# Two layers on eight cores: the projection starts in pieces, the rotation reads PSUM, and GpSimd splits the weights of all MoE units

## The chip, the cores and the metric

The kernel runs on the 8 cores of one Trainium2 chip, one program for all, without traffic between the cores. The time is device microseconds of the slowest core. A core has TensorE (PE), VectorE (DVE), ScalarE (ACT), GpSimd (POOL), and SyncE (SP), which issues all DMAs here. Span and device time differ: the span runs from the first to the last instruction of a core.

## The reference, cut to what matters

Two pre-norm layers on x of 4 x 256 x 256, in float32:

```python
x = x + _L0_attn_ref(_layernorm(x, axis=-1), ...)
x = x + _L0_ffn_ref(_layernorm(x, axis=-1), ...)
x = x + _L1_attn_ref(_layernorm(x, axis=-1), ...)
x = x + _L1_ffn_ref(_layernorm(x, axis=-1), ...)
```

The first block norms its input again by `rms_norm`, projects q, k, v and a gate of 64 columns, norms q and k by head (16 heads of 16), rotates them (`q * cos + rotate_half(q) * sin`), attends in a window of 64, passes a value-side memory through a two-layer MLP with SiLU, and ends in a gated MLP of 682. The second is an MLP with an expert term. The third is latent attention with 16 heads of 128, the weights of which are multiplied together ("fused") before use. The last is a mixture of 16 experts of 176, six for each token, and a shared expert of 352:

```python
gate_up = jnp.einsum('th,eoh->teo', xf, w1)
act = _silu_and_mul(gate_up)
moe_out = jnp.einsum('te,tei,ehi->th', combine, act, w2)
```

## The kernel before, in words

A core has one half of one batch row: it computes the first three blocks for both tiles of 128 tokens (tile 0 its own, tile 1 the other half), and the last part of the third and the MoE for tile 0 alone. Each engine runs a list written by hand (`tensor`, `scalar`, `vector`, `gpsimd`, `sync`), with semaphore waits between them; `mark` counts up, `at` is what to wait for. The order in each list is the order of execution, so a waiting instruction holds back all that stands behind it on its engine.

**Head.** SyncE issues x of both tiles, the first constants (`sm`), all of `w_qkv` (128 x 1664 floats), the rest of the constants (`sm2`, with the rotation tables and the mask), `w_wo`, and then the other weights in the order of `PIECES`: four `fuse` pieces, `mem`, `ffn` and so on up to `moe0`. TensorE runs nine warm-up matmuls over `ones` (L361), turns the normed input of both tiles (L321, `turn`), waits for `w_qkv` and projects (L370): for each tile 512 columns of q and k into one bank and 320 of v and gate into the next. ScalarE squares q and k (L807), copies them out as `QKf` (L808), and copies v (L811). VectorE sums the squares (L1089), multiplies `QKf` by sine and cosine (L1103, L1107), adds (L1114), brings an inverse root by Newton steps, and writes Q (L1129). Tile 0's Newton steps are on GpSimd. TensorE fills the wait with the products of the fused weights (L341, L354), turns Q and K (L382), and begins the scores (L408, the mask, and L415).

**Middle.** GpSimd sums a bias term `bacc` over the 16 heads (L1456, L1459), which also frees the fused weights' place for `moe1`, then computes the inverse roots of the norms (`rs`, L1411), each of which ScalarE or VectorE uses to scale, and TensorE then turns the result (`NB`, L321).

**MoE.** 18 units (two halves of the shared expert, 16 experts) of 2 x 352 columns of weights. Units 0 and 1 (`WHOLE`) are fp32 matmuls over the whole weights (L736). For the others weights and input are split in a high part, rounded to fp32r, and the remaining low part, and three fp32r products are summed for each of two halves of the rows (L743). `split` (L285 high, L287 low) runs on GpSimd, seven units ahead of the last norm, and on VectorE for units 9, 12 and 15; the parts have seven pairs of buffers.

## Time and profile before

| | us |
|---|---|
| median of 3 runs | 158.04 (157.09 to 158.41) |
| the profiled execution's own time | 157.79 |
| its span, slowest core (6) | 156.0 |
| spans of the cores | 154.1 to 156.0 |
| TensorE busy | 143.9 (92%) |
| VectorE, ScalarE, GpSimd busy | 81.6, 68.4, 70.8 |

In the timeline a row gives start, length, engine, line, operation, output and inputs, count, and in brackets the idle time before it with what ended it. An fp32 matmul shows as two records of two passes each. "PEld" is the load of weights into TensorE. In a stretch the granted clock is the share of full speed that TensorE was allowed: 1.00 is 2.4 GHz, 0.50 is 1.2 GHz.

### The profile page before, as it was taken

The numbers are of one execution on the slowest core, as the hardware profiler recorded it, in microseconds if no ns is written. First come the engines' busy times: TensorE is split into PE (matmuls) and PEld (weight loads), VectorE is DVE, ScalarE is ACT, GpSimd is POOL, SyncE is SP. The second block draws the span as 40 slices with busy tenths as digits, with TensorE's granted clock in tenths as the row PEclk, the third lists the DMA queues.
The fourth block names the chain that finished last, engine by engine and source line by source line (L and its number), as shares of the span: only waits on it lengthen the run. The fifth ranks groups of instructions, "written<-read, shape, count | busy, mean of one in ns | idle before, by whom it ended". The sixth has DMA issues, their size and how long they took to land.

```text
span 156.0 us, 3075 instructions; the slowest of 8 cores (154.1 to 156.0 us)
## 1 busy us (share of the span) xinstructions
PE 143.9 (92%) x1165; PEld 120.1 (77%) x1165; DVE 81.6 (52%) x241; ACT 68.4 (44%) x211; POOL 70.8 (45%) x98
## 2 busy tenths in 40 slices
...
GB/s 79 231 296 290 337 323 355 333 311 340 328 209 258 286 275 0 0 4 0 0 71 316 271 362 95 303 4 2 0 0 0 4 0 0 0 4 0 0 0 34
DMA packets 4622, 22.31 MB, mean 143 GB/s; under 512 B 640, under 2 KB 1152, under 8 KB 2944
## 3 DMA queue, kind: packets, MB, share of 16 engines
...
q8 instruction: 9, 0.15, 0.3%
q14 instruction: 5, 0.04, 0.1%
HBM read 21.99 MB, written 0.13 MB: 142 GB/s over the span
## 4 chain that ended last, share of the span: by engine, by line
PE 76%; DVE 9%; ACT 5%; DMA 5%; issue 2%; SPq 1%; POOL 0%; ACTq 0%
PE ps L743 10%; PE ps L528 7%; PE ps L763 7%; PE ps L370 5%; PE ps L465 5%; DMA w_qkv<-in_w 5%; PE ps L473 4%; PE ps L537 3%; PE ps L685 3%; PE ps L691 3%; PE ps L415 3%; PE ps L664 3%; PE ps L650 3%; PE ps L628 2%; PE ps L424 2%
## 5 line engine op out<-in xcount | busy, mean ns | idle before, releaser
L1411 POOL TENSOR_TENSOR rs<-ve,negh 128x1 f32<-128x1 f32 x11 | 6.6, 607 | 48.6 <-DVE ve L1041 27.0
L1005 ACT ACTIVATE SG<-ps 128x176 f32<-128x176 f32 x18 | 5.7, 317 | 16.1 <-PE ps L743 16.0
L763 PE MATMUL ps<-fuse_place,QT 128*128 128x256 f32 (+1 forms) x50 | 12.2, 381 | 0.1
L1459 POOL TENSOR_TENSOR bacc<-bacc,btmp 128x256 f32<-128x256 f32 x15 | 11.3, 753 | 1.3
L1398 DVE SCALAR_TENSOR_TENSOR rope_place<-SG,cw,ps 128x176 f32<-128x176 f32 x16 | 6.1, 393 | 10.8 <-ACT SG L1005 10.8
L528 PEld LDWEIGHTS ps<-HT,mlp_place 128*128 128x128 f32 x96 | 11.0, 192 | 0.1
L528 PE MATMUL ps<-HT,mlp_place 128*128 128x128 f32 x96 | 11.0, 275 | 0.0
L370 PE MATMUL ps<-w_qkv,HT 128*128 128x512 f32 (+1 forms) x16 | 8.5, 706 | 2.3 <-DMA w_qkv<-in_w 2.3
L972 ACT ACTIVATE P<-ps,l1m 128x256 f32<-128x256 f32 x16 | 7.4, 469 | 6.7 <-DVE l1m L1330 6.6
L763 PEld LDWEIGHTS ps<-fuse_place,QT 128*128 128x128 f32 (+1 forms) x50 | 9.0, 190 | 1.4 <-ACT QT L1020 0.5
L854 ACT ACTIVATE P<-ps,mx 128x128 f32<-128x128 f32 x32 | 9.5, 437 | 1.0 <-DVE mx L1169 1.0
L370 PEld LDWEIGHTS ps<-w_qkv,HT 128*128 128x128 f32 x16 | 4.2, 268 | 6.4 <-issue 3.6
L1456 POOL TENSOR_SCALAR btmp<-fuse_place 128x256 f32<-128x256 f32 x15 | 8.1, 538 | 0.2
L1169 DVE TENSOR_REDUCE mx<-ps 128x4 f32<-128x512 f32 x8 | 5.2, 686 | 5.2 <-PE ps L415 5.2
L465 PE MATMUL ps<-MEMT,mlp_place 128*128 128x128 f32 x64 | 7.7, 277 | 0.1
L465 PEld LDWEIGHTS ps<-MEMT,mlp_place 128*128 128x128 f32 x64 | 7.5, 192 | 0.3 <-ACT MEMT L873 0.2
L341 PEld LDWEIGHTS ps<-fuse_place 128*128 128x128 f32 (+1 forms) x64 | 6.0, 165 | 0.5 <-issue 0.4
L341 PE MATMUL ps<-fuse_place 128*128 128x65 f32 (+1 forms) x64 | 6.2, 245 | 0.0
L664 PE MATMUL ps<-SM,P 128*128 128x128 f32 x32 | 4.9, 277 | 1.0 <-ACT P L972 1.0
L1326 DVE TENSOR_REDUCE l1m<-ps 128x2 f32<-128x512 f32 x8 | 5.4, 678 | 0.7 <-PE ps L650 0.7
L691 PE MATMUL ps<-NTW,UT 128*128 128x256 f32 x16 | 5.1, 398 | 0.7 <-DVE UT L1342 0.7
L861 ACT COPY PTd<-ps 128x512 f32<-128x512 f32 x8 | 5.2, 650 | 1.2 <-PE ps L424 1.2
...
## 6 DMA issues: line engine op xcount, KB each, us to landing
fuse_place<-in_w SPq DMA_DIRECT2D x4, 1158.0 KB, 16.0
mlp_place<-in_w SPq DMA_DIRECT2D x4, 1056.0 KB, 13.3
...
w_moe<-in_w SPq DMA_DIRECT2D x1, 1056.0 KB, 18.3
fuse_place<-in_w SPq DMA_DIRECT2D x1, 1056.0 KB, 6.6
```

What stands on the lines that cost most here:

```text
L341: p = x.matmul(bank[fuse_bank[j]][0:QROWS[k], k * 130 + i * 65:k * 130 + i * 65 + 65], uq[:, k * 128:k * 128 + QROWS[k]], uk, start=True, ...
L370: p = x.matmul(bank[b][:, 0:n], HT[:, k, t * 128:t * 128 + 128], W["qkv"][:, k * 832 + o:k * 832 + o + n], start=k == 0, stop=k == 1)
L465: p = x.matmul(bank[2 + s][:, i * 128:i * 128 + 128], mem_w(j, k), MEMT[:, k, t * 128:t * 128 + 128], start=k == 0, stop=k == 1)
L528: p = x.matmul(bank[b + which][:, i * 128:i * 128 + 128], ffn_w(j, which, k), HT[:, k, t * 128:t * 128 + 128], start=k == 0, stop=k == 1)
L664: p = x.transpose(bank[4 + j % 2][:, s * 128:s * 128 + 128], PB[j % 3][:, i, kc * 128:kc * 128 + 128], ident)
L691: x.matmul(bank[2][:, 0:256], UT[j % 2][:, :], NTW[:, j, :], start=False, stop=j == 7, skip_group_check=True).then_inc(*mark("l1o", j))
L743: p = x.matmul(b, HTP[i][:, k, :], part(u)[j][:, k * 2 * EXP_HID:(k + 1) * 2 * EXP_HID], start=k == 0 and n == 0, stop=k == 1 and n == 2)
L763: p = x.matmul(bank[2][:, 0:256], HMT[g % 2][0:n, i * 128:i * 128 + 128], moe_down(c)[0:n, :], start=c == 0, stop=c == MOE_CHUNKS - 1, ski ...
L854: p = x.activation(P[u % 3][:, i, :], bank[u % 4][:, i * KEYS:(i + 1) * KEYS], ACT.Exp, bias=mx[:, u, i:i + 1], scale=-1.0)
L972: p = x.activation(PB[j % 3][:, i, :], bank[l1_score_bank[j % 3]][:, i * 256:i * 256 + 256], ACT.Exp, bias=l1m[:, j, 4 + i:5 + i], scale=- ...
L1456: x.tensor_scalar(to[:, :], wo, bv, 1.0, ALU.mult, ALU.mult).then_inc(*mark("bt"))
L1459: x.tensor_tensor(bacc[:, :], bacc[:, :], to[:, :], ALU.add).then_inc(*mark("bt"))
```

## The change

1. DMAs: x of tile 0, `sm`, x of tile 1, then the 512 columns of q and k (`w_qk`), the rotation tables (`sm2`), the 320 columns of v and gate (`w_vg`). The mask and what stands behind it (`sm3`) come after `fuse2`, `w_wo` after `fuse3`.
2. TensorE: eleven warm-ups, turn of tile 0, six more warm-ups, the first product of tile 0, turn of tile 1, then the other products.
3. Sines and cosines read q and k in PSUM; `QKf` is gone. The normed inputs `XN` are computed between the row minima of the attention; `gq` is computed by ScalarE.
4. All 18 units are split, by GpSimd alone. The low part is written over the unit's own weights, the high parts have 14 buffers. Units 0 to 2 are split ahead of the first block's rsqrts, 3 to 5 between them, 6 to 13 after the third block's latents, and 14 to 17 once the experts' shares (`cw`) are there. The three products of a unit come in the order high by high, high by low, low by high.

TensorE's list at the start. Before (L321 the turns, L370 the projection):

```order
L361 MATMUL ps<-ones 128x128 x9
L321 MATMUL ps<-SM,NB 128x128 x4
L370 MATMUL ps<-w_qkv,HT 128x512 x2
L370 MATMUL ps<-w_qkv,HT 128x320 x2
L370 MATMUL ps<-w_qkv,HT 128x512 x2
L370 MATMUL ps<-w_qkv,HT 128x320 x2
```

Now (L362 the warm-ups, L372 the projection):

```order
L362 MATMUL ps<-ones 128x128 x11
L321 MATMUL ps<-SM,NB 128x128 x2
L362 MATMUL ps<-ones 128x128 x6
L372 MATMUL ps<-w_qkv,HT 128x512 x2
L321 MATMUL ps<-SM,NB 128x128 x2
L372 MATMUL ps<-w_qkv,HT 128x320 x2
L372 MATMUL ps<-w_qkv,HT 128x512 x2
L372 MATMUL ps<-w_qkv,HT 128x320 x2
```

The turn of tile 1 has moved behind the first product, and eight warm-ups have been added, six of them behind the turn of tile 0.

GpSimd's list from the last step of `bacc` on. Before (L1411 the rsqrts, L1464 the residual sum, L285 and L287 the splits):

```order
L1459 TENSOR_TENSOR bacc<-bacc,btmp 128x256
L1411 TENSOR_TENSOR rs<-ve,negh 128x1
L1464 TENSOR_TENSOR X<-X 128x256
L1411 TENSOR_TENSOR rs<-ve,negh 128x1
L1464 TENSOR_TENSOR X<-X 128x256
L1411 TENSOR_TENSOR rs<-ve,negh 128x1 x4
L1469 TENSOR_TENSOR X<-X,SM 128x256
L285 TENSOR_SCALAR part0hi<-w_moe 128x704
L287 TENSOR_TENSOR part0lo<-w_moe,part0hi 128x704
```

Now (L1441 the rsqrts, L1498 the residual sum, L1435 and L1437 the splits):

```order
L1489 TENSOR_TENSOR bacc<-bacc,btmp 128x256
L1435 TENSOR_SCALAR high<-moe_place 128x704
L1437 TENSOR_TENSOR moe_low<-moe_place,high 128x704
L1435 TENSOR_SCALAR high<-moe_place 128x704
L1437 TENSOR_TENSOR moe_low<-moe_place,high 128x704
L1435 TENSOR_SCALAR high<-moe_place 128x704
L1437 TENSOR_TENSOR moe_low<-moe_place,high 128x704
L1441 TENSOR_TENSOR rs<-ve,negh 128x1
L1498 TENSOR_TENSOR X<-X 128x256
L1435 TENSOR_SCALAR high<-fuse_place 128x704
L1437 TENSOR_TENSOR fuse_low<-fuse_place,high 128x704
L1435 TENSOR_SCALAR high<-fuse_place 128x704
```

Three splits have moved ahead of the first rsqrt, and two, the first of which is seen here, ahead of the second.

The diff, cut to its core:

```diff
 RSQRT_BITS = 1597463007.0
...
-WHOLE = 2
-SPLIT_BEFORE = 7
-VECTOR_SPLITS = (9, 12, 15)
-WARM_UP = 9
+HIGH_SLOTS = 14
+WARM_UP = (11, 6)
...
-PIECES = [("qkv", 2 * (3 * D + GATE_HID)), ("wo", 2 * D)]
+PIECES = [("qkv", 2 * (3 * D + GATE_HID))]
 PIECES += [(f"fuse{i}", 4 * FUSE_N) for i in range(4)]
+PIECES += [("wo", 2 * D)]
 PIECES += [(f"mem{i}", 2 * 512) for i in range(4)]
 PIECES += [(f"ffn{i}", 2 * 768) for i in range(3)]
...
-    fuse_place = sb("fuse_place", [128, HEADS * FUSE_N])
-    mlp_place = sb("mlp_place", [128, 8 * 512 + 6 * 768])
+    raw = ExitStack()
+    fuse_place = sb("fuse_place", [128, HEADS * FUSE_N], of=raw)
+    mlp_place = sb("mlp_place", [128, 8 * 512 + 6 * 768], of=raw)
+    moe0_place = sb("moe0_place", [128, MOE_N], of=raw)
+    raw.close()
+
+    fuse_low = sb("fuse_low", [128, HEADS * FUSE_N], R32)
+    mlp_low = sb("mlp_low", [128, 8 * 512 + 6 * 768], R32)
+    moe0_low = sb("moe0_low", [128, MOE_N], R32)
...
+    HIGH = [sb(f"high{i}", [128, 4 * EXP_HID], R32) for i in range(6)]
     QH = sb("QH", [128, L1H // 2, 2, TILE], R32)
-
-    SPLITS = 7
-    PARTS = [[sb(f"part{i}{n}", [128, 4 * EXP_HID], R32) for n in ("hi", "lo")] for i in range(SPLITS)]
+    HIGH += [sb(f"high{i}", [128, 4 * EXP_HID], R32) for i in range(6, HIGH_SLOTS)]
 
...
-    def split(e, x, kind, u):
-
-        e.wait_ge(*at(f"w_moe{u // 3}"))
-        if u >= WHOLE + SPLITS:
-            e.wait_ge(*at("moeg", u - SPLITS))
-        hi, lo = part(u)
-        x.tensor_scalar(hi[:, :], unit_w(u), 1.0, 0.0, ALU.mult, ALU.add).then_inc(*mark(kind))
-        e.wait_ge(*now(kind))
-        x.tensor_tensor(lo[:, :], unit_w(u), hi[:, :].bitcast(F32), ALU.subtract).then_inc(*mark(kind))
-        S.value["split", u] = now(kind)
+
+        return HIGH[u % HIGH_SLOTS][:, :], unit_low(u)
+
+    def unit_low(u):
+        low, o = (moe0_low, 0) if u < 3 else (fuse_low, 0) if u < 6 else (mlp_low, (u // 3 - 2) * MOE_N)
+        return low[:, o + u % 3 * 4 * EXP_HID:o + (u % 3 + 1) * 4 * EXP_HID]
 
...
         e.wait_ge(*at("ones"))
-        for _ in range(WARM_UP):
-            x.matmul(bank[7][:, 0:128], ones[:, :], ones[:, :], start=True, stop=True)
+        def keep_warm(n):
+            for _ in range(n):
+                x.matmul(bank[0][:, 0:128], ones[:, :], ones[:, :], start=True, stop=True)
+
+        keep_warm(WARM_UP[0])
         e.wait_ge(*at("sm"))
-        for t in range(NT):
-            turn(0, t)
-        e.wait_ge(*at("w_qkv"))
-        for t in range(NT):
+        turn(0, 0)
+        keep_warm(WARM_UP[1])
+
+        def project(t, o, n, b):
             turned(0, t)
-            for o, n, b in ((0, 512, 2 * t), (512, 320, 2 * t + 1)):
-                for k in range(2):
-                    p = x.matmul(bank[b][:, 0:n], HT[:, k, t * 128:t * 128 + 128], W["qkv"][:, k * 832 + o:k * 832 + o + n],
-                                 start=k == 0, stop=k == 1)
-                p.then_inc(*mark("proj", t, b % 2))
+            for k in range(2):
+                p = x.matmul(bank[b][:, 0:n], HT[:, k, t * 128:t * 128 + 128], W["qkv"][:, k * 832 + o:k * 832 + o + n],
+                             start=k == 0, stop=k == 1)
+            p.then_inc(*mark("proj", t, b % 2))
+
+        e.wait_ge(*at("w_qk"))
+        project(0, 0, QK_N, 0)
+        turn(0, 1)
+        e.wait_ge(*at("w_vg"))
+        project(0, QK_N, D + GATE_HID, 1)
+        project(1, 0, QK_N, 2)
+        project(1, QK_N, D + GATE_HID, 3)
 
...
-            if u < WHOLE:
+            e.wait_ge(*at("split", u))
+            for n, (i, j) in enumerate(((0, 0), (0, 1), (1, 0))):
+                if i:
+                    e.wait_ge(*at("htlo"))
+                else:
+                    e.wait_ge(*at("hthi"))
                 for k in range(2):
-                    p = x.matmul(b, HT[:, k, 0:128], moe_w(u, k), start=k == 0, stop=k == 1)
-            else:
-
-                e.wait_ge(*at("htlo"))
-                e.wait_ge(*at("split", u))
-                for k in range(2):
-                    for n, (i, j) in enumerate(((0, 0), (0, 1), (1, 0))):
-                        p = x.matmul(b, HTP[i][:, k, :], part(u)[j][:, k * 2 * EXP_HID:(k + 1) * 2 * EXP_HID],
-                                     start=k == 0 and n == 0, stop=k == 1 and n == 2)
+                    p = x.matmul(b, HTP[i][:, k, :], part(u)[j][:, k * 2 * EXP_HID:(k + 1) * 2 * EXP_HID],
+                                 start=k == 0 and n == 0, stop=k == 1 and n == 2)
             p.then_inc(*mark("moeg", u))
...
         x.copy(identb[:, :], ident)
-        for t in range(NT):
-            turn_copy(0, t, small("nw")[:, 0:1])
-        e.wait_ge(*at("sm2"))
-        x.activation(MB[:, :, :].rearrange("p t k -> p (t k)"), small("mask"), ACT.Copy, scale=-1.0).then_inc(*mark("maskb"))
-        for t in range(NT):
-            pa, pv = bank[2 * t], bank[2 * t + 1]
+        turn_copy(0, 0, small("nw")[:, 0:1])
+
+        def squared(t):
             e.wait_ge(*at("proj", t, 0))
-            x.activation(SQ[t][:, :], pa[:, :], ACT.Square).then_inc(*mark("sq", t))
-            x.copy(QKf[t][:, :], pa[:, :]).then_inc(*mark("qkf", t))
+            x.activation(SQ[t][:, :], bank[2 * t][:, :], ACT.Square).then_inc(*mark("sq", t))
+
+        def values(t):
+            pv = bank[2 * t + 1]
             e.wait_ge(*at("proj", t, 1))
             x.activation(gth[:, t, :], pv[:, 256:320], ACT.Tanh, scale=0.5).then_inc(*mark("gth", t))
             x.copy(VK[t][:, :, 0:16], pv[:, 0:256].rearrange("p (h d) -> p h d", d=16)).then_inc(*mark("v", t))
+
+        squared(0)
+        turn_copy(0, 1, small("nw")[:, 0:1])
+        values(0)
+        squared(1)
+        values(1)
 
...
         fuse(4)
+        e.wait_ge(*at("sm3"))
+        x.activation(MB[:, :, :].rearrange("p t k -> p (t k)"), small("mask"), ACT.Copy, scale=-1.0).then_inc(*mark("maskb"))
         heads_turned(1)
         fuse(5)
+        dk = small("dk")
+        e.wait_ge(*at("gt"))
         for t in range(NT):
-
-            e.wait_ge(*at("gq"))
+            x.activation(gq[:, t:t + 1], gt[:, t:t + 1], ACT.Identity, bias=dk[:, t:t + 1], scale=dk[:, t:t + 1]).then_inc(
+                *mark("gq", t))
+        for t in range(NT):
+
+            e.wait_ge(*at("gq", t))
             e.wait_ge(*at("q2", t))
...
-        for t in range(NT):
+            if t:
+                e.wait_ge(*at("sm"))
+                turn_copy(0, 0, small("nw")[:, 1:2])
             normalize(0, t)
-        for t in range(NT):
-            turn_copy(0, t, small("nw")[:, 1:2])
 
...
-        for t in range(NT):
+        e.wait_ge(*now("tab"))
+        turn_copy(0, 1, small("nw")[:, 1:2])
+
+        def inputs_normed(t):
             e.wait_ge(*at("rs", 5, t))
             x.tensor_scalar(XN[:, t, :], X[:, t, :], mv[:, 0, t, 0:1], rs[:, 5, t:t + 1], ALU.subtract, ALU.mult).then_inc(*mark("xn", t))
-        e.wait_ge(*now("tab"))
 
...
         keys_turned(0)
         keys_turned(1)
-        e.wait_ge(*at("gt"))
-        x.scalar_tensor_tensor(out=gq[:, :], in0=gt[:, :], scalar=1.0, in1=small("dk"), op0=ALU.add, op1=ALU.mult).then_inc(*mark("gq"))
 
         def least(u):
...
         weighed(2)
+        inputs_normed(0)
         least(7)
         weighed(3)
+        inputs_normed(1)
         weighed(4)
 
...
-            if u + 6 in VECTOR_SPLITS:
-                split(e, x, "splitV", u + 6)
...
+        def split(u):
+
+            e.wait_ge(*at(f"w_moe{u // 3}"))
+            if u >= HIGH_SLOTS:
+                e.wait_ge(*at("moeg", u - HIGH_SLOTS))
+            high, low = part(u)
+            x.tensor_scalar(high, unit_w(u), 1.0, 0.0, ALU.mult, ALU.add).then_inc(*mark("high"))
+            e.wait_ge(*now("high"))
+            x.tensor_tensor(low, unit_w(u), high.bitcast(F32), ALU.subtract).then_inc(*mark("split", u))
 
         def rsqrt(L, t):
...
+        e.wait_ge(*at("tqk", 1, 0))
+        e.wait_ge(*at("vk", 1))
+        for u in range(3):
+            split(u)
         for t in range(NT):
             rsqrt(1, t)
             e.wait_ge(*at("x1", t))
             x.tensor_tensor(X[:, t, :], X[:, t, :], X1[:, t, :], ALU.add).then_inc(*mark("xs", t))
+            e.wait_ge(*at("weigh", 7))
+            for u in ((3, 4), (5,))[t]:
+                split(u)
         for L in (2, 3):
             for t in range(NT):
                 rsqrt(L, t)
         e.wait_ge(*at("nb", 3, 0))
+        e.wait_ge(*at("sm3"))
         x.tensor_tensor(X[:, 0, :], X[:, 0, :], small("bo"), ALU.add).then_inc(*mark("xb"))
 
         e.wait_ge(*at("ckvt", 1))
-        units = [u for u in range(WHOLE, UNITS) if u not in VECTOR_SPLITS]
-        for u in units[:SPLIT_BEFORE]:
-            split(e, x, "splitP", u)
+        for u in range(6, HIGH_SLOTS):
+            split(u)
         rsqrt(4, 0)
-        for u in units[SPLIT_BEFORE:]:
-            split(e, x, "splitP", u)
+        e.wait_ge(*at("cw"))
+        for u in range(HIGH_SLOTS, UNITS):
+            split(u)
 
     def sync(x_):
         e = Waits(x_)
-        for t in range(NT):
-            x_.dma_start(X[:, t, :], xv[:, t, :]).then_inc(*mark(f"xin{t}", by=16))
+        x_.dma_start(X[:, 0, :], xv[:, 0, :]).then_inc(*mark("xin0", by=16))
         x_.dma_start(SM[:, 0:SM_EARLY], sm[:, 0:SM_EARLY]).then_inc(*mark("sm", by=16))
-        x_.dma_start(W["qkv"], w[128 * W_OFF["qkv"]:128 * (W_OFF["qkv"] + SIZE["qkv"])].rearrange("(p n) -> p n", p=128)).then_inc(
-            *mark("w_qkv", by=16))
-        x_.dma_start(SM[:, SM_EARLY:SM_N], sm[:, SM_EARLY:SM_N]).then_inc(*mark("sm2", by=16))
+        x_.dma_start(X[:, 1, :], xv[:, 1, :]).then_inc(*mark("xin1", by=16))
+        qkv = w[128 * W_OFF["qkv"]:128 * (W_OFF["qkv"] + SIZE["qkv"])].rearrange("(p k n) -> p k n", p=128, k=2)
+        qkv_to = W["qkv"].rearrange("p (k n) -> p k n", k=2)
+        x_.dma_start(qkv_to[:, :, 0:QK_N], qkv[:, :, 0:QK_N]).then_inc(*mark("w_qk", by=16))
+        x_.dma_start(SM[:, SM_EARLY:SM_LATE], sm[:, SM_EARLY:SM_LATE]).then_inc(*mark("sm2", by=16))
...
@@ -1497,6 +1537,8 @@
                 e.wait_ge(*at("ffny", 1, 1))
             x_.dma_start(W[name], w[128 * W_OFF[name]:128 * (W_OFF[name] + n)].rearrange("(p n) -> p n", p=128)).then_inc(
                 *mark("w_" + name, by=16))
+            if name == "fuse2":
+                x_.dma_start(SM[:, SM_LATE:SM_N], sm[:, SM_LATE:SM_N]).then_inc(*mark("sm3", by=16))
         e.wait_ge(*at("st"))
         x_.dma_start(out, X1[:, 0, :]).then_inc(*mark("out", by=16))
         e.wait_ge(*at("out"))
```

## Rows read from the trace of the kernel before

**Rows 1.** Spans and granted clock of the cores, from the list of cores.

```profile
core 3: 154.1 us, clock 0.989
core 6: 156.0 us, clock 0.978
```

**Rows 2.** The chain of waits of core 6; start us, us, what.

```profile
2.09 7.03 DMA w_qkv<-in_w
...
16.65 0.61 ACT rope_place L807
...
25.10 1.11 DVE Q L1129
...
28.16 0.59 PE ps L408 x2
```

**Rows 3.** Timeline of core 3, start of the scores; start us, us, engine, instruction.

```profile
26.44 0.59 PE L408 MATMUL ps<-MB,identb 128*128 128x512 bf16 x2 [0.18 <-ACT QT L824]
```

**Rows 4.** Core 6 in stretches; length, TensorE busy, granted clock, DMA share, GB/s.

```profile
7.00:8.00 1.00, 0.00 (x0) 0.88 1.05 265
...
14.00:15.00 1.00, 1.00 (x4) 0.71 0.89 287
...
24.80:26.20 1.40, 0.00 (x0) 1.00 0.90 329
...
30.00:45.00 15.00, 14.88 (x252) 1.00 1.00 327
```

**Rows 5.** Timeline of core 6, weight loads of the projection.

```profile
11.03 0.34 PEld L370 LDWEIGHTS ps<-w_qkv,HT 128*128 128x128 f32 x1 [0.52 <-issue]
...
11.88 0.34 PEld L370 LDWEIGHTS ps<-w_qkv,HT 128*128 128x128 f32 x1 [0.52 <-issue]
...
15.16 0.19 PEld L370 LDWEIGHTS ps<-w_qkv,HT 128*128 128x128 f32 x1 [0.24 <-issue]
...
15.59 0.19 PEld L370 LDWEIGHTS ps<-w_qkv,HT 128*128 128x128 f32 x1 [0.24 <-issue]
```

**Rows 6.** Timeline of core 6, VectorE's first reduction of the head.

```profile
13.68 0.69 DVE L1089 TENSOR_REDUCE ss<-rope_place 128x32 f32<-128x512 f32 x1 [2.35 <-ACT rope_place L807]
```

**Rows 7.** DMAs of core 6 issued at 3.51: KB, us from issue to landing.

```profile
fuse_place<-in_w SPq DMA_DIRECT2D x1, 1158.0 KB, 12.5
```

**Rows 8.** Timeline of core 6, the rsqrts on GpSimd and the turn behind the first.

```profile
56.51 1.03 POOL L1411 TENSOR_TENSOR rs<-ve,negh 128x1 f32<-128x1 f32 x1 [11.41 <-DVE ve L1219]
...
58.24 0.38 PE L321 MATMUL ps<-SM,NB 128*128 128x128 f32 x2
...
64.62 0.55 POOL L1411 TENSOR_TENSOR rs<-ve,negh 128x1 f32<-128x1 f32 x1 [6.38 <-DVE ve L1219]
...
118.72 0.55 POOL L1411 TENSOR_TENSOR rs<-ve,negh 128x1 f32<-128x1 f32 x1 [7.30 <-DVE ve L1041]
```

**Rows 9.** Timeline of core 6, DMA issues of SyncE.

```profile
28.08 1.49 SPq L1498 DMA_DIRECT2D w_moe<-in_w  x1
...
45.19 1.28 SPq L1498 DMA_DIRECT2D fuse_place<-in_w  x3
```

**Rows 10.** DMAs of core 6, the one issued at 28.08: KB, us to landing.

```profile
w_moe<-in_w SPq DMA_DIRECT2D x1, 1056.0 KB, 18.3
```

**Rows 11.** Core 3, issue of the same load, and us to landing.

```profile
27.63 1.13 SPq L1498 DMA_DIRECT2D w_moe<-in_w  x1
...
w_moe<-in_w SPq DMA_DIRECT2D x1, 1056.0 KB, 19.4
```

**Rows 12.** Splits of core 6 by tile; ns of one min/median/max, first and last start.

```profile
L285 POOL TENSOR_SCALAR part5hi<-mlp_place x2: 781/920/1060, 106.3 to 135.1; 128x704 fp32r<-128x704 f32 x2
...
L287 POOL TENSOR_TENSOR part5lo<-mlp_place,part5hi x2: 1694/1954/2214, 107.2 to 136.2; 128x704 fp32r<-128x704 f32 x2
```

**Rows 13.** The chain of waits of core 6, start of the MoE.

```profile
121.37 2.46 PE ps L736 x8
...
123.83 2.91 PE ps L743 x18
```

More of the change, by code:

```diff
@@ L51 @@
 SM_EARLY = SM_OFF["cos"][0]
+SM_LATE = SM_OFF["mask"][0]
+QK_N = 2 * D
 QROWS = (128, QC + 1 - 128)
 FUSE_N = (QC + 1) + (KVC + 1) + KVC + 1 + D
-PIECES = [("qkv", 2 * (3 * D + GATE_HID)), ("wo", 2 * D)]
+PIECES = [("qkv", 2 * (3 * D + GATE_HID))]
 PIECES += [(f"fuse{i}", 4 * FUSE_N) for i in range(4)]
+PIECES += [("wo", 2 * D)]
 PIECES += [(f"mem{i}", 2 * 512) for i in range(4)]
@@ L144, in program @@
             W[name] = moe_down_place[:, i * 8 * D:i * 8 * D + n]
+        elif name == "moe0":
+            W[name] = moe0_place[:, :]
         elif name == "moe1":
@@ L175, in program @@
     rope_place = sb("rope_place", [128, max(NT * 3 * 512, MOE_HID)])
-    SQ, QKf, QC_ = ([rope_place[:, (NT * i + t) * 512:(NT * i + t + 1) * 512] for t in range(NT)] for i in range(3))
+    SQ, QC_ = ([rope_place[:, (NT * i + t) * 512:(NT * i + t + 1) * 512] for t in range(NT)] for i in range(2))
     ss = sb("ss", [128, NT, 32])
@@ L227, in program @@
     Q2 = [sb(f"Q2_{t}", [128, 2 * HEADS, 2 * DH], of=early) for t in range(NT)]
+    W["qkv"] = sb("w_qkv", [128, SIZE["qkv"]], of=early)[:, :]
+    VK = [sb(f"VK{t}", [128, HEADS, VKW], of=early) for t in range(NT)]
     for name, n in PIECES:
@@ L232, in program @@
     XN = sb("XN", [128, NT, D], of=early)
-    VK = [sb(f"VK{t}", [128, HEADS, VKW], of=early) for t in range(NT)]
     AV = sb("AV", [128, NT, D], of=early)
@@ L267, in ffn_w @@
         return W[f"ffn{j // 2}"][:, o:o + 128]
-    def moe_w(e, k):
-        o = e % 3 * 4 * EXP_HID + k * 2 * EXP_HID
-        return W[f"moe{e // 3}"][:, o:o + 2 * EXP_HID]
     def unit_w(u):
@@ L1097, in sines @@
         def sines(t):
-            e.wait_ge(*at("qkf", t))
-            q4 = QKf[t][:, :].rearrange("p (s h d) -> p s h d", s=2, d=16)
+            q4 = bank[2 * t].rearrange("p (s h d) -> p s h d", s=2, d=16)
             o4 = SQ[t][:, :].rearrange("p (s h d) -> p s h d", s=2, d=16)
@@ L1107, in cosines @@
             x.tensor_tensor(QC_[t][:, :].rearrange("p (s h d) -> p s h d", s=2, d=16),
-                            QKf[t][:, :].rearrange("p (s h d) -> p s h d", s=2, d=16),
+                            bank[2 * t].rearrange("p (s h d) -> p s h d", s=2, d=16),
                             CT[:, t, :, :].unsqueeze(2).to_broadcast([128, 2, 16, 16]), ALU.mult).then_inc(*mark("cos", t))
```

2 lines of the change are left out of this document (1 added, 1 removed).

## The prediction

> **What bounds the kernel now.** I read the spans of the cores first, then the chain of waits, then the head in stretches of one microsecond, then GpSimd's timeline and the landings of the DMAs. The profiled execution took 157.79 us; its slowest core is core 6 with a span of 156.0, so 1.8 us lie around the span [rows 1]. The median of the runs is 158.04, 0.25 above this execution; I sum against 157.79 and do not correct for it.
>
> The chain on core 6 starts with the load of `w_qkv`, which lands at 9.11; TensorE projects, ScalarE squares the first bank of the second tile, then VectorE works nearly without a gap until Q of the second tile is written at 26.2, TensorE turns it, and the attention scores start at 28.16 [rows 2]. From there on TensorE carries most of the chain. Two cores show how stiff that rest is: scores start at 28.16 on core 6 and at 26.44 on core 3, the spans are 156.0 and 154.1, so from the scores to the end it is 127.8 and 127.7 us [rows 1 to 3]. What is won ahead of the scores thus reaches the end, unless something behind them does not move along.
>
> **Head.** `w_qkv` is 832 KB. The change loads its 512 KB for q and k as a DMA of its own; the 320 KB (0.33 MB) that come later would take 1.26 us at the 265 GB/s between 7 and 8 us [rows 4], so the first projection can start at about 7.85. The clock weighs as much: its granted share falls to 0.50 late in that microsecond and is back at 1.00 at about 14.6 [rows 4]. Weight loads in the projection follow each other by 0.85 us at the low level (1.2 GHz) and by 0.43 at the high one (2.4 GHz), one for each pass of 512 columns [rows 5]. The first product, two 512-column matmuls of two passes each, is 3.41 us low or 1.71 high. Ahead of the fall TensorE had nothing to do from 6.9 to 9.16. Now it has eleven warm-up matmuls instead of nine, the transposes of tile 0, and six more (1.3 us at the high level): it idles about 1 us, from 6.8 to 7.85. Between 24.8 and 26.2 it idled 1.4 us and the clock stayed at 1.00 [rows 4]. I take it that the clock holds.
>
> VectorE then starts on tile 0 at 7.85 + 1.71 + 0.65, the square of 0.61 [rows 2] with its hand-over, so 10.2; its copy of the turned second tile, now in front, costs about 0.1, so 10.3 to 10.4. Before it was 13.68 [rows 6]: **3.3 us** earlier, or 1.6 with the clock low. VectorE's 12.5 us from there to Q hardly change. Sines and cosines now read PSUM; a reduction of 512 elements out of SBUF takes 0.69 [rows 6] and the ones out of PSUM behind the scores the same, so I take zero, with +0.4 as upper bound (six reads by 0.06). ScalarE's two copies QKf vanish, but they stood beside VectorE's reductions and free nothing. The normed inputs move from ahead of the projection, where VectorE idled, to between the row minima of the attention, where it waits for scores: nothing, at worst their 0.7. `gq` goes to ScalarE as two small activations of 0.2, in front of VK, where ScalarE waits for the first minimum anyway.
>
> Next late in the head would be the fused weights. `fuse0`, issued at 3.51, landed 12.5 us later [rows 7], at 16.0; with `wo` and the late constants (0.56 MB, 1.8 us) now behind it that is about 14.2, where the projections end (13.7) and half a microsecond of waiting does not reach VectorE. `fuse2` and the mask behind it come 1.7 us earlier too and are needed at 21 and 24, which they meet by my count with little to spare. Scores start at 28.16 - 3.3 = 24.9.
>
> **GpSimd, where gain is given back.** GpSimd was idle from 45.1 on and took the rsqrt of the first tile at 56.51 (`rs`, 1.03); ScalarE scaled with it, and TensorE turned the result at 58.24, straight behind the work it had. That is 1.73 us from the start of `rs` to TensorE [rows 8]. The change puts the splits of units 0, 1 and 2 ahead of that rsqrt. They wait for `w_moe0`, and this DMA does not move: the same 13.3 MB stand up to its end in both versions, and the DMA engines' share was 1.00 with 327 GB/s from 30 to 45 us [rows 4]. Issued at 28.08 [rows 9] it landed 18.3 us later [rows 10], at 46.4; on core 3 it was 27.63 + 19.4 = 47.0 [rows 11]. A split is 0.78 for the high part and 1.69 for the low one with 0.04 between them [rows 12], 2.51 us. Three take 7.5, so GpSimd reaches the rsqrt at 54.0 on core 6 and at 54.5 on a core like core 3, and TensorE turns at 55.7 to 56.3. Without the splits it would be 58.24 - 3.3 = 54.9. So of 3.3 us on core 6 only **2.0 to 2.5** pass this point, and the cores are drawn together there, since they hang on the load and not on their heads. ScalarE's next SiLU, queued behind its scaling, adds up to 0.2.
>
> The other splits have room. Units 3 and 4 (5.0 us) run from 55.8 to 60.8, the second rsqrt is wanted at 64.62 - 2.3 = 62.3. Units 6 to 13 take 20.1 us from about 91.5, so until 111.6, and the last rsqrt is wanted at 118.72 - 2.3 = 116.4 [rows 8]. Units 14 to 17 follow it and take 10 to 13 us, done before TensorE comes to unit 14. VectorE loses three splits in the MoE, where it was not on the chain: nothing.
>
> **MoE start.** Units 0 and 1 were whole fp32 matmuls, 2.46 us on the chain. They become twelve fp32r matmuls, of which 18 took 2.91 [rows 13]: 1.94. **0.5 us** less.
>
> **Sum** on the slowest core: turned at 56.3 (a core with a late load), from there to the end 156.0 - 58.24 = 97.8, minus 0.5, plus 0.1 for the SiLU, plus 1.8 around the span: 155.5; with a load in the middle, 46.5, it is 155.0. I take **155.3 us**.
>
> A rule speaks against the change: the Trainium skill, "SBUF — State Buffer", section "SBUF: two separate sides", says that GpSimd and VectorE share one port pair as an exclusive lock, and that a VectorE instruction with two SBUF inputs holds it against GpSimd for its whole length. By it the splits, which now run beside the memory MLP's products on VectorE, would wait for each of these. By it alone the sum would be about that of rival (c). The trace agrees as far as it goes: beside VectorE's own splits, GpSimd's took up to 1.06 and 2.21 [rows 12].
>
> **Rivals.** (a) *The clock falls all the same.* For it: it fell on core 6 and, by the mean of 0.989, on core 3 [rows 1]; against it: the idle time halves. Scores at 26.5, TensorE would turn at 56.6, hardly later than the load lets it: 155.6. Chance 0.15. (b) *GpSimd does not bind*, because `w_moe0` lands 1.5 us earlier or the splits are quicker: the head's gain arrives whole, 24.9 + 127.8 - 0.5 + 1.8 = 154.0. Chance 0.12. (c) *The splits stretch* beside VectorE. At 1.06 + 2.21 + 0.04 three take 9.9 us instead of 7.5: 157.7. Chance 0.13. (d) *Slower: `w_moe0` lands later.* Until now the DMA engines had nothing behind it; `moe1` waited for `bacc` until 45.19 [rows 9]. With `bacc` done at about 42, 3.2 MB more are queued while it is under way. If they share the engines with it, it lands later, and everything behind the rsqrt with it, one for one. From a landing at 51.4 on, 4.4 us later, the kernel is slower by over 1%; with 51.6 it takes 159.9. Against it: the loads landed in the order of their issue. Chance 0.05. (e) *The rotation or the fused weights cost a microsecond more than allowed*: up to 1.1 us of it hides in the wait for the rsqrt: 155.5. Chance 0.05. The forecast as told has 0.50.
>
> **Range and chances.** Below, (b) at 154.0 less 0.2 for a luckier load: 153.8. Above, the bounds of the load (0.5), the SiLU and the normed inputs reach 156.8, and (c) 157.7, of which I take in the larger part: 157.4. A measurement of this kernel tells about 1%, 1.6 us, from no change: faster is under 156.46, slower above 159.62. Faster are the forecast with 0.47 of its 0.50, (a) 0.12, (b) 0.12 and (e) 0.03: 0.74. Slower are (d) and a remainder: 0.06. The rest, 0.20, is the same.
>
> **What would show it.** Granted clock 1.00 from 6 to 14 us and weight loads of the projection 0.43 apart. VectorE's first reduction at 10.3, scores at 24.9. GpSimd's first split starts at 46 to 47, when `w_moe0` lands, `rs` behind the third split at 54.0 to 54.5, and TensorE has a gap of 0.8 to 1.5 us ahead of the transposes of the second norm, put down to ScalarE's NB. If that gap is missing, it was (b); if single splits take over 3 us, (c); if the first split starts after 48, (d). The first two units of the MoE take 1.9 us. The prediction fails if TensorE waits in the head for fused weights for longer than a microsecond, or if from scores to end it is not 128 to 129 us.

## The result and the profile after

The changed kernel takes 158.71 us (median of 20 runs, 158.00 at the lowest), the kernel before 157.88 (20 runs, 156.86 to 158.56). The ratio is 1.0058, with a 95% interval of 1.0034 to 1.0082: no change by the 1% bound, by a small but measured amount to the slow side. 155.3 was forecast and 157.4 was the upper end of the range. In some executions the cores of one die run longer at a lower clock than the others; all ratios here leave such runs out (five of these 20). The profiled execution took 158.17. Its cores:

```profile
core 0: 154.5 us, clock 1.000
core 1: 156.1 us, clock 0.989
core 2: 154.1 us, clock 1.000
core 3: 156.4 us, clock 0.989
core 4: 153.8 us, clock 1.000
core 5: 156.0 us, clock 0.989
core 6: 154.1 us, clock 1.000
core 7: 154.8 us, clock 0.999
```

In the kernel before seven cores had a mean clock of 0.975 to 0.989. Only core 7 showed 1.000, and there the record misleads: its weight loads at 10.37, 11.22 and 12.08 us stand 0.85 apart, the low level's distance. Now there are two groups: five cores end at 153.8 to 154.8, and cores 1, 3 and 5, with 0.989, end at 156.0 to 156.4. The slowest core sets the time. What follows is read on core 3, with core 0 as its counterpart.

**The head came as forecast** in this execution. TensorE at the start of core 3 (start, length, instruction, idle time before and its releaser), then VectorE:

```profile
6.24 1.50 PE L362 MATMUL ps<-ones 128*128 128x128 f32 x12
8.52 1.98 PE L372 MATMUL ps<-w_qkv,HT 128*128 128x512 f32 x4 [0.77 <-DMA w_qkv<-in_w]
...
11.17 0.69 DVE L1111 TENSOR_REDUCE ss<-rope_place 128x32 f32<-128x512 f32 x1
```

The six added warm-ups close the idle time to 0.77 us, and the first product takes 1.98 from its first start to its last end. The reduction that stood at 13.68 [rows 6] is at 11.17 here and at 10.22 on core 6, where the load landed earlier. Scores start at 24.80 on core 3 and at 23.87 to 24.80 on all, against 26.44 to 28.16 before.

**The chain of waits** of core 3 (start, length, what), from SyncE's last issue ahead of the scores to the start of the memory MLP's second product:

```profile
27.88 20.20 DMA moe_place<-in_w
48.23 0.79 POOL high L1435
49.09 1.67 POOL moe_low L1437
50.77 0.76 POOL high L1435
51.60 1.91 POOL moe_low L1437
53.51 0.74 POOL high L1435
54.34 1.98 POOL moe_low L1437
...
57.44 0.69 PE ps L321 x2
58.13 4.84 PE ps L483 x16
62.97 5.36 PE ps L538 x48
```

The chain no longer runs through the head at all. Up to 57.4 us it is the load of `w_moe0` and three splits: GpSimd binds. The wait as TensorE and ScalarE show it:

```profile
54.04 1.03 PE L493 MATMUL ps<-w_wo,ATT 128*128 128x256 f32 x4
57.44 0.69 PE L321 MATMUL ps<-SM,NB 128*128 128x128 f32 x2 [2.37 <-ACT NB L908]
...
56.88 0.51 ACT L908 ACTIVATE NB<-X,rs 128x256 f32<-128x256 f32 x1 [3.82 <-POOL rs L1441]
```

TensorE runs out of work at 55.1 and has a gap of 2.4 us, where 0.8 to 1.5 was forecast. On the eight cores the gap is 2.36 to 2.91 and the turn starts at 56.5 to 57.5. From the start of the scores to the end it is 129.8 to 131.8 us on the eight cores, where the prediction called itself failed outside 128 to 129.

**What the gap does to the clock** stands in the stretches around it. Busy time of PE, PEld, DVE, ACT and POOL with the number of instructions, then the granted clock, the DMA engines' share and GB/s. Core 3:

```profile
54.00:56.00 2.00, 1.07 (x6) 0.62 (x5) 0.79 (x1) 0.00 (x0) 1.92 (x2) 1.00 0.56 229
56.00:58.00 2.00, 0.56 (x3) 0.56 (x4) 0.10 (x1) 0.99 (x2) 2.00 (x4) 0.85 0.03 12
58.00:60.00 2.00, 2.00 (x6) 1.61 (x6) 1.08 (x2) 0.37 (x1) 1.92 (x2) 0.50 0.00 0
60.00:62.00 2.00, 2.00 (x9) 1.68 (x8) 0.00 (x0) 0.00 (x0) 1.92 (x3) 0.80 0.00 0
62.00:64.00 2.00, 2.00 (x16) 1.90 (x15) 0.55 (x2) 0.39 (x1) 0.84 (x1) 1.00 0.00 0
```

And core 0, with the same gap of 2.36:

```profile
56.00:58.00 2.00, 0.79 (x5) 0.74 (x6) 0.52 (x2) 1.30 (x3) 2.00 (x3) 1.00 0.03 12
58.00:60.00 2.00, 2.00 (x11) 1.77 (x10) 0.86 (x2) 0.06 (x1) 1.92 (x2) 1.00 0.00 0
60.00:62.00 2.00, 2.00 (x16) 1.87 (x15) 0.42 (x1) 0.38 (x1) 1.92 (x3) 1.00 0.00 0
```

From 58 to 60 core 0 gets through 11 matmuls at 1.00 and core 3 through 6 at 0.50 (1.2 GHz), both fully busy. From the turn to the end it is 156.4 - 57.44 = 98.96 us on core 3, 98.64 on core 1, 98.94 on core 5, but 97.3 on core 0 and 97.2 on core 6. **The fall costs about 1.6 us** on a core that it strikes. Of the other runs only spans and mean clocks are recorded, and they say that a fall is the common case: of the 120 core spans in the 15 runs compared, 79 have a mean clock below 0.993 and a median of 156.1, and 41 lie above it with 154.4. In each of the 15 runs the slowest core is one of the 79. In three of them it has a clock of 0.978, a span of 157.9 or 158.0 and a time of 159.7 to 159.8: twice the loss of a core at 0.989. Where it lost the second half no trace shows. This is a part of what lies between the profiled 158.17 and the median of 158.71.

### The profile page after: what moved, and what is told of

Same layout as the page of the kernel before. It is cut to its first block, busy times and chain, and to the rows that moved or that the text cites. A ratio compares the mean times of both kernels' runs of the same rounds, so it can differ in the third digit from the quotient of the medians.

```text
span 156.4 us, 3122 instructions; the slowest of 8 cores (153.8 to 156.4 us)
## 1 busy us (share of the span) xinstructions
PE 145.1 (93%) x1185; PEld 123.1 (79%) x1185; DVE 74.3 (47%) x234; ACT 67.8 (43%) x211; POOL 80.1 (51%) x108
## 4 chain that ended last, share of the span: by engine, by line
PE 54%; SPq 17%; DMA 13%; POOL 6%; DVE 4%; ACT 3%; issue 2%; ACTq 0%; POOLq 0%
SPq L1538 14%; DMA moe_place<-in_w 13%; PE ps L751 11%; PE ps L538 7%; PE ps L771 7%; POOL moe_low L1437 4%; PE ps L547 3%; PE ps L483 3%; PE ps L695 3%; PE ps L701 3%; PE ps L674 3%; PE ps L660 3%; PE ps L638 2%; PE ps L762 2%; POOL high L1435 1%
## 5 line engine op out<-in xcount | busy, mean ns | idle before, releaser
L1441 POOL TENSOR_TENSOR rs<-ve,negh 128x1 f32<-128x1 f32 x11 | 6.0, 553 | 29.4 <-DVE ve L1061 22.1
L1437 POOL TENSOR_TENSOR mlp_low<-mlp_place,high 128x704 fp32r<-128x704 f32 x12 | 20.3, 1688 | 1.0
L1435 POOL TENSOR_SCALAR high<-mlp_place 128x704 fp32r<-128x704 f32 x12 | 9.4, 781 | 9.7 <-PE ps L617 5.3
L751 PE MATMUL ps<-high,HThi 128*128 128x352 f32 x36 | 10.0, 358 | 0.0
L751 PE MATMUL ps<-high,HTlo 128*128 128x352 f32 x36 | 8.8, 325 | 0.0
L362 PE MATMUL ps<-ones 128*128 128x128 f32 x34 | 6.6, 374 | 1.0 <-POOL ones L1444 1.0
L483 PE MATMUL ps<-mlp_place,KT 128*128 128x256 f32 x24 | 7.1, 450 | 0.0
L362 PEld LDWEIGHTS ps<-ones 128*128 128x128 f32 x34 | 6.2, 284 | 1.0 <-POOL ones L1444 1.0
## 6 DMA issues: line engine op xcount, KB each, us to landing
mlp_place<-in_w SPq DMA_DIRECT2D x3, 768.0 KB, 24.8
```

What stands on the lines that cost most here:

```text
L362: x.matmul(bank[0][:, 0:128], ones[:, :], ones[:, :], start=True, stop=True)
L483: p = x.matmul(bank[4 + t][:, 0:256], HB[2 * t + s][:, i * 128:i * 128 + 128], W[f"mem{j // 2}"][:, j % 2 * 512 + 256:j % 2 * 512 + 512], ...
L751: p = x.matmul(b, HTP[i][:, k, :], part(u)[j][:, k * 2 * EXP_HID:(k + 1) * 2 * EXP_HID], start=k == 0 and n == 0, stop=k == 1 and n == 2)
L1435: x.tensor_scalar(high, unit_w(u), 1.0, 0.0, ALU.mult, ALU.add).then_inc(*mark("high"))
L1437: x.tensor_tensor(low, unit_w(u), high.bitcast(F32), ALU.subtract).then_inc(*mark("split", u))
```

## Experiments

The first four ran in one round, where the kernel before took 158.18, and the last four in a second round, where it took 159.56. In the second round every traced kernel has stretches with a granted clock of 0.81 although TensorE is busy (last section); what made the rounds differ is not known. Ratios are to the kernel before in the same round.

### Splits 0 to 5 behind the rsqrts

```diff
-        for u in range(3):
-            split(u)
         for t in range(NT):
             rsqrt(1, t)
...
-            for u in ((3, 4), (5,))[t]:
+            for u in ((0, 1), (2, 3))[t]:
                 split(u)
         for L in (2, 3):
             for t in range(NT):
                 rsqrt(L, t)
+                if L == 2 and t == 0:
+                    split(4)
+                    split(5)
```

> The change, with the splits of units 0 to 5 moved behind the rsqrts: 0 and 1 after the first rsqrt of the first block, 2 and 3 after the second, 4 and 5 after the first of the next block. Theory A (GpSimd's order behind the late load costs 2.4 to 2.9 us of idle TensorE, and the clock's fall in that gap 1.7 us more): TensorE turns the second norm's first tile at 54 to 55 without a gap over 0.3, the clock stays at 1.00 from 54 to 64, and the kernel takes 153.5 to 154.5. Rival B (the time lies in what the splits do, beside VectorE or as fp32r products, wherever they stand): 156.5 or more.

154.36 us (153.98 to 154.99), ratio **0.9772** [0.9707, 0.9836]: faster, with 2% inside the interval. GpSimd, then TensorE, of core 0:

```profile
53.32 0.97 POOL L1441 TENSOR_TENSOR rs<-ve,negh 128x1 f32<-128x1 f32 x1 [10.97 <-DVE ve L1240]
54.27 0.72 POOL L1496 TENSOR_TENSOR X<-X 128x256 f32<-128x256 f32 x1
54.96 0.78 POOL L1435 TENSOR_SCALAR high<-moe_place 128x704 fp32r<-128x704 f32 x1
...
54.13 1.03 PE L493 MATMUL ps<-w_wo,ATT 128*128 128x256 f32 x4
55.00 0.38 PE L321 MATMUL ps<-SM,NB 128*128 128x128 f32 x2
```

The rsqrt waits for VectorE alone, the turn follows the product ahead of it without a gap, the clock is 1.00 on all eight cores and the spans are 151.2 to 152.2. The place of the first six splits in GpSimd's list, three of which stood ahead of the first rsqrt, is the whole distance from 158.7 to 154.4. This version, called the first version below, beats both kernels.

### The head's changes alone

The kernel before, with the loads in pieces, the warm-ups, the order of the turns and the rotation from PSUM, but with its own splits and its own places for them:

```diff
-WARM_UP = 9
+WARM_UP = (11, 6)
...
+        x_.dma_start(qkv_to[:, :, 0:QK_N], qkv[:, :, 0:QK_N]).then_inc(*mark("w_qk", by=16))
```

> The kernel before with the head of the change alone: DMAs in pieces, warm-ups, rotation out of PSUM, normed inputs later, gq on ScalarE; the splits and the MoE as before (units 0 and 1 whole). Theory A: scores at 24.3 to 24.9, then the 127.7 us of before, so 152.1 to 152.7 for the span and 154.0 to 154.5 for the kernel. Rival F (part of the loss is in the head, such as the normed inputs or late weights): over 155.

154.45 us (154.24 to 154.64), ratio **0.9773** [0.9714, 0.9832]: nearly the whole gain of the first version is the head's. Scores start at 23.56 to 25.04, and from there to the end it is 152.3 - 24.56 = 127.7 on core 0 and 152.8 - 25.04 = 127.8 on core 3, as in [rows 1 to 3]. With all units split (the first version) it is 152.2 - 24.92 = 127.3 on core 0 and 151.2 - 23.87 = 127.3 on core 6, so 0.4 us less. The chain of core 0 of the first version has most of it at the start of the MoE:

```profile
118.10 5.04 PE ps L751 x30
```

These are the first five units, where [rows 13] have 2.46 + 2.91 = 5.37 for them: 0.33 us. The MoE's gain is there in the traces, smaller than the 0.5 forecast and too small for the runs' times.

### Ten more matmuls in the gap

```diff
+        e.wait_ge(*at("wn", 7))
+        for _ in range(10):
+            x.matmul(bank[7][:, 0:128], ones[:, :], ones[:, :], start=True, stop=True)
         turn(1, 0)
         mem_down(1, 0)
```

> The change, with ten more matmuls over ones (2.2 us at 2.4 GHz) in front of the transposes of the second norm's first tile, where TensorE idles 2.4 to 2.9 us on ScalarE's NB. Theory A: the transposes still come at 56.5 to 57.5, but the clock stays at 1.00 on all cores behind them, no core is at 156 any more, spans are 153.8 to 155.2 and the kernel takes 156.5 to 157.0. Rival C (the lower clock on three cores is not what makes them slowest): 158 to 159 as before.

156.96 us (156.36 to 161.58), ratio **0.9921** [0.9885, 0.9957]. The turn is where it was, 56.6 to 57.6 on seven cores, so the first rsqrt binds as before; what changed is the clock. Core 4:

```profile
56.00:58.00 2.00, 1.64 (x14) 1.45 (x14) 0.55 (x1) 0.99 (x2) 1.98 (x3) 1.00 0.02 8
58.00:60.00 2.00, 2.00 (x11) 1.75 (x10) 1.18 (x2) 0.37 (x1) 1.92 (x2) 1.00 0.00 0
```

Of 72 core spans in nine runs 3 have a clock below 0.993, where the change had 79 of 120. Useless work in the gap is worth 1.4% of the change's time, 2.1 us. That separates the two losses: the late turn stays, the clock's part is gone. From the turn to the end it is 97.2 to 97.3 us on all eight cores.

One of the 3 is core 5 of the trace, and its clock fell in the head: 0.50 from 20 to 22 us, after TensorE had been busy 1.35 and 1.30 us in the two stretches of 2 us before. Its scores start at 26.11 instead of 23.9 to 24.7. So the head's waits are not free of this risk either.

### The later loads held back

SyncE issues `moe1` and what follows only when `w_moe0` has landed:

```diff
                 e.wait_ge(*at("fuse", 5))
                 e.wait_ge(*at("bacc"))
+                e.wait_ge(*at("w_moe0"))
```

> The change, with SyncE waiting for the landing of w_moe0 before it issues moe1, so that nothing is queued behind w_moe0. Theory D (w_moe0 landed 1.4 us later than before because moe1 and the down weights were issued at 42 and shared the DMA engines with it): the first split starts at 46.3 to 47.1 instead of 47.4 to 48.5, TensorE turns at 55.5 to 56.3, the clock falls on fewer cores, 155.5 to 157. Rival E (the load is later for another reason, as the DMAs in smaller pieces at the head): the first split stays at 47.4 to 48.5 and the time at 158 to 159.

Ratio 0.9961 [0.9916, 1.0005] from six of its twelve runs, the lowest at 156.9: no difference from the kernel before is shown, and about 1% less than the change's 1.0058. Its trace is read on cores 0 to 5, as cores 6 and 7 have 0.81 from 62 us on (last section). Core 3:

```profile
47.33 0.78 POOL L1435 TENSOR_SCALAR high<-moe_place 128x704 fp32r<-128x704 f32 x1 [5.37 <-DMA moe_place<-in_w]
...
55.33 0.95 POOL L1441 TENSOR_TENSOR rs<-ve,negh 128x1 f32<-128x1 f32 x1 [0.28 <-DVE ve L1240]
```

The first split starts at 46.7 to 47.3 instead of 47.4 to 48.5. In the mean of all eight cores `w_moe0` lands at 46.9 instead of 47.8, and in the three experiments above, where nothing held the later loads back, at 47.4 to 47.5. So 0.5 to 0.9 us of the late landing came from the transfers behind it, of 1.3 in all (46.5 in the kernel before). Three splits from there still end later than the rsqrt was wanted, VectorE's last step ahead of it is late too (0.28 of waiting, see the fifth experiment), TensorE's gap is 1.6 to 2.4, and on cores 0 and 4 the clock fell again (0.989; 155.6 and 155.2 against 153.7 to 154.2). So the queue is a part of the cause of the gap and not the larger one.

### The splits alone, with the head of before

The second experiment reversed: old head, the change's splits in the change's places.

```diff
+        for u in range(3):
+            split(u)
         for t in range(NT):
             rsqrt(1, t)
```

> The kernel before with the splits of the change alone: all 18 units on GpSimd in the places of the change, head as before. Theory A: GpSimd reaches the first rsqrt when w_moe0 has landed (46.4 to 47) and three splits are done, 54.1 to 55, before VectorE's 55 to 56.4 on most cores, so TensorE has no gap, turns at 56.5 to 58.3 as before, and the fp32r units give 0.5: 157.3 to 157.8, ratio 0.996. Rival K (the splits cost something of their own in the middle or in the MoE): over 158.5.

159.83 us, ratio 1.0013 [0.9982, 1.0044], where 0.996 was expected. The first split starts at 45.9 to 47.9 and GpSimd is through with the third by 53.9 to 55.8, but the rsqrt starts at 55.2 to 56.8, since on every core it waits for VectorE. VectorE is late because GpSimd held it up. Core 1, VectorE, then GpSimd:

```profile
53.75 1.87 DVE L1206 SCALAR_TENSOR_TENSOR X<-AV,XN 128x256 f32<-128x256 f32 x1
...
53.66 1.68 POOL L1410 TENSOR_TENSOR moe_low<-moe_place,high 128x704 fp32r<-128x704 f32 x1
56.83 0.94 POOL L1414 TENSOR_TENSOR rs<-ve,negh 128x1 f32<-128x1 f32 x1 [1.49 <-DVE ve L1214]
```

The sum `X` came 0.1 us after the low part had started, and took 1.87 instead of 0.42. On cores 1, 2 and 5 this gives TensorE a gap of 0.6 to 0.9 us in front of the turn; on core 4, the slowest (scores at 28.23, 158.1), VectorE lost 0.2 and there is no gap. So the splits cost something even behind the old head, which I had not expected. That this is what eats the MoE's gain is argued and not shown: the interval leaves room for 0.3 us of gain.

### Without the added warm-ups

The first version with `WARM_UP` alone changed:

```diff
-WARM_UP = (11, 6)
+WARM_UP = (9, 0)
```

> The first experiment (splits behind the rsqrts, 154.36 us) with nine warm-up matmuls in front and none between the turn and the projection, instead of eleven and six. Theory G (the added matmuls keep the clock through the wait for w_qk): TensorE idles from about 6 to 8, the granted clock falls on most cores before or in the projection, scores come 1.2 to 1.7 us later on those, and the kernel takes 155.3 to 156.3. Rival H (the shorter wait for the smaller load would have kept the clock by itself): 154.0 to 154.6.

159.05 us, ratio **0.9964** [0.9914, 1.0015]: of the head's 2.3% hardly 0.4% is left. About 0.9 to 1.9 us was expected for this (155.3 to 156.3 against 154.36); it is 1.9%, 3 us. TensorE on core 5, then on core 6:

```profile
8.47 3.78 PE L372 MATMUL ps<-w_qkv,HT 128*128 128x512 f32 x4 [2.87 <-DMA w_qkv<-in_w]
```

```profile
7.48 1.98 PE L372 MATMUL ps<-w_qkv,HT 128*128 128x512 f32 x4 [1.83 <-DMA w_qkv<-in_w]
```

And core 5 in stretches:

```profile
7.00:8.00 1.00, 0.00 (x0) 0.00 (x0) 0.03 (x1) 0.00 (x0) 1.00 (x3) 0.71 0.89 259
8.00:14.00 6.00, 5.53 (x9) 2.84 (x10) 1.77 (x10) 0.86 (x2) 0.68 (x5) 0.50 0.99 314
14.00:16.00 2.00, 2.00 (x6) 1.03 (x5) 1.90 (x6) 0.50 (x2) 1.34 (x5) 0.94 1.01 324
```

On six cores the clock fell in the wait for the load (2.3 to 2.9 us), by the length of their first product (3.3 to 3.8 us); on cores 3 and 6 (1.97 and 1.83) it held, with scores at 23.93 and 23.75. On core 5 the fall lasts over six microseconds and slows all the projections, not the first product alone; its scores and those of cores 4 and 7 come at 27.4 to 27.8. On cores 0 to 2 it lasts about half as long, and their scores come at 25.8 to 26.1.

### Rotation from SBUF

The first version with the copies `QKf` on ScalarE back, and sines and cosines reading them.

```diff
+            x.copy(QKf[t][:, :], bank[2 * t][:, :]).then_inc(*mark("qkf", t))
...
+            e.wait_ge(*at("qkf", t))
+            q4 = QKf[t].rearrange("p (s h d) -> p s h d", s=2, d=16)
...
-                            bank[2 * t].rearrange("p (s h d) -> p s h d", s=2, d=16),
+                            QKf[t].rearrange("p (s h d) -> p s h d", s=2, d=16),
```

> The first experiment with ScalarE's copies QKf back and the rotation reading them. Theory A: the reads of PSUM neither cost nor save on VectorE's path, 154.2 to 154.7, scores within 0.3 us of the first experiment. Rival I (the freed ScalarE or the shorter VectorE instructions, 0.75 and 0.68 instead of 0.79 and 0.74, carry part of the gain): scores 0.4 to 1 us later, 154.8 to 155.4.

156.16 us, ratio 0.9774 [0.9717, 0.9832], the first version's within 0.0002, with scores at 23.5 to 24.8, no later than the first version's 23.9 to 24.9. Reading PSUM shows no gain here; each interval spans 0.6% to both sides.

### The q, k, v and gate weights as one load

The first version with one DMA for all of `w_qkv`:

```diff
-        x_.dma_start(qkv_to[:, :, 0:QK_N], qkv[:, :, 0:QK_N]).then_inc(*mark("w_qk", by=16))
+        x_.dma_start(qkv_to[:, :, :], qkv[:, :, :]).then_inc(*mark("w_qk", by=16))
...
-        x_.dma_start(qkv_to[:, :, QK_N:], qkv[:, :, QK_N:]).then_inc(*mark("w_vg", by=16))
```

> The first experiment with the weights of q, k, v and gate in one DMA again. Theory A: the first product waits 1.2 us longer, so the scores come at 25.2 to 26.2; the longer wait may let the clock fall on some cores (1.7 more there): 155.4 to 157. Rival J (the load is not what the first product waits for, or VectorE's start hides it): 154.0 to 154.7.

158.0 us, ratio 0.9872 [0.9813, 0.9931]: a load in pieces is worth about 1.0%, 1.6 us. Scores start at 24.5 to 25.4, in the mean 0.6 later than in the first version and 0.9 later than in the experiment before this one. The rest lies with the two slowest cores, 4 and 5 (156.2 and 155.5, the others 153.5 to 155.1). Core 4:

```profile
14.00:16.00 2.00, 2.00 (x18) 1.68 (x16) 1.83 (x6) 1.26 (x5) 1.60 (x5) 1.00 0.97 301
16.00:20.00 4.00, 4.00 (x35) 2.69 (x32) 3.90 (x15) 2.51 (x17) 3.49 (x9) 0.82 0.95 321
20.00:24.00 4.00, 3.51 (x28) 2.60 (x25) 3.90 (x12) 2.53 (x12) 3.75 (x6) 0.81 1.02 341
24.00:28.00 4.00, 4.00 (x54) 2.67 (x56) 1.87 (x5) 2.49 (x9) 2.27 (x4) 0.81 1.01 346
```

Here TensorE had not idled, and the clock stood at 0.81, not at 0.50. Whether the whole load has to do with this stretch or these two cores would have had it anyway, one trace doesn't tell.

## Why the prediction was wrong, by its own steps

**The head.** Right in the trace, with its sizes: the clock held on all cores, the first product 1.98 for 1.71 and the projection starts at 7.6 to 8.5 for 7.85, VectorE's first reduction at 10.2 to 11.2 for 10.3, scores 23.9 to 24.8 for 24.9. Reads of PSUM show no cost. The fused weights were a little later than priced: TensorE waits for them 1.22 us in one piece on core 6 (at 17.58), over the microsecond that the prediction named as a sign of failing, and at most 0.65 on the others. It did no harm, as core 6 has the earliest scores of the eight. The experiments show what the gain of 3.6 us is made of. By far the most is the kept clock: the warm-ups alone carry 3 us and the smaller load 1.6; the two exceed 3.6 together, so they overlap. Rival (a) did not occur in the trace; core 5 of the experiment with ten more matmuls shows that a fall in the head still happens.

**GpSimd gives the gain back.** The mechanism was right, two terms were too small and one too large. *"This DMA does not move"*: it landed at 47.2 to 48.4 instead of 46.4 to 47.0. 0.5 to 0.9 us of it is the transfers issued behind it, at 41.4 to 42.3 instead of 43.9 to 45.2: rival (d), at a fifth or less of the size at which it would have decided. The rest stays open. *Three splits*: on core 3 8.05 us (48.23 to 56.28) instead of 7.5, all of it in the low parts, 1.67, 1.91 and 1.98. That is rival (c) at about a fifth of its size. *The way from the rsqrt to TensorE* was 1.2 to 1.5 instead of 1.73, a small gain. (On core 0 the rsqrt waited another 0.28 for VectorE.) Together the turn came at 57.44 instead of 56.3, **1.1 us** later, and the gap was 2.4 to 2.9 instead of 0.8 to 1.5.

The low parts and VectorE get into each other's way, and both sides of it are in the trace. Core 0 of the kernel before, VectorE's instruction two ahead of the rsqrt; then core 0 of the change, the same instruction and the third low part; then core 3, the same instruction, which meets the second low part, and what follows:

```profile
54.90 0.22 DVE L1216 SCALAR_TENSOR_TENSOR ve<-mv 128x1 f32<-128x1 f32 x1
```

```profile
53.72 1.69 DVE L1237 SCALAR_TENSOR_TENSOR ve<-mv 128x1 f32<-128x1 f32 x1
...
53.72 1.67 POOL L1437 TENSOR_TENSOR moe_low<-moe_place,high 128x704 fp32r<-128x704 f32 x1
```

```profile
52.68 0.84 DVE L1237 SCALAR_TENSOR_TENSOR ve<-mv 128x1 f32<-128x1 f32 x1
...
53.63 1.16 DVE L1221 SCALAR_TENSOR_TENSOR KT<-TA 128x512 f32<-128x512 f32 x1
```

One column for each partition takes 1.69 us on core 0, just as long as the low part beside it, where it took 0.22 in the kernel before; on core 3 it ends at 53.52, when the second low part ends (51.60 + 1.91 = 53.51). The product into `KT` (0.69 in the kernel before) then takes 1.16 beside a high part, and as it is ahead of the third low part, that one stretches to 1.98. By the Trainium skill, "SBUF — State Buffer", section "SBUF: two separate sides", a GpSimd instruction that reads SBUF and a VectorE instruction with two SBUF inputs shut each other out: whichever starts first has the shared ports for its whole instruction. The trace agrees to some hundredths of a microsecond. It also shows what the prediction did not price: most of the waiting is VectorE's, and GpSimd loses at most 0.2 to 0.3 for each collision.

**The step that failed** is "from there to the end 156.0 - 58.24 = 97.8, minus 0.5". On core 0 it is 97.3 and the step holds; on the core that ends last it is 98.96. I checked the clock in the head, where TensorE idled 1.4 us in the kernel before without harm, and not in the gap that my own sum had put at 55 us, so the sum carries that gap with nothing for the clock. With 1.1 for the late turn and 1.6 for the clock, 155.5 becomes 158.2, the profiled execution's 158.17. Without the fall the change would have taken 57.53 + 97.3 + 1.8 = 156.6, inside the range; ten matmuls in the gap gave 156.96.

The Trainium skill, "TensorE: Matmul & The Clock Gate", section "What's actually happening", says that the gate passes fewer pulses when TensorE has been less busy of late. The trace agrees where it fell, on core 3 from 1.00 ahead of the gap to 0.50 behind it; core 0 kept 1.00 over the same gap.

**The MoE.** 0.4 of the 0.5 us are there: 127.3 against 127.7 from scores to end without a gap between. The first five units take 5.04 instead of 5.37. The other splits caused no wait on the chain. **Rivals** (b) and (e) did not occur. What was missing was a rival that joins the two halves of the text: GpSimd late, hence TensorE idle, hence the clock low.
